# One-hots of a count matrix as half floats, those of sources made item by item

**Profiler page.** How to read it: one execution, slowest core, us unless ns; L and a number is a source line. 1 busy time by engine, 2 the same in 40 slices (tenths; PEclk the granted TensorE clock), 3 DMA queues, 4 the chain that set the end, 5 groups by cost and what they waited for, 6 DMA issues and landing times.

```text
span 2022.5 us, 26623 instructions
## 1 busy us (share of the span) xinstructions
PE 1486.6 (74%) x6327; PEld 1102.1 (54%) x6327; DVE 1295.8 (64%) x3141; ACT 795.3 (39%) x2714; POOL 537.6 (27%) x582
## 2 busy tenths in 40 slices
PE   5854556579999999577777787877504307999998
PEld 3632222257777777345555555555203205788887
DVE  7567999973443443479999999999678208211111
ACT  1222777720110110037766677776657306300000
POOL 0000000000000000377777777775005362100000
PEclk9666988989999999769999989999756758999999
DMA  4001343435676675488777777777330210899884
GB/s 166 0 8 50 163 195 163 185 139 197 234 279 236 231 277 216 129 256 248 243 239 239 236 231 239 242 239 218 119 66 33 57 49 0 162 172 168 162 162 81
DMA packets 201572, 340.19 MB, mean 168 GB/s; under 512 B 33489, under 2 KB 137179, under 8 KB 195291
## 3 DMA queue, kind: packets, MB, share of 16 engines
q1 hardware_dynamic: 165739, 225.23, 37.4%
q0 software_dynamic: 35712, 113.55, 18.5%
HBM read 236.31 MB, written 99.66 MB: 166 GB/s over the span
## 4 chain that ended last, share of the span: by engine, by line
PE 47%; DVE 29%; issue 14%; ACT 4%; DVEq 3%; POOL 2%; DMA 1%; ACTq 1%; SPq 0%; POOLq 0%
PE ps L1144 13%; PE ps L1036 12%; PE ps L1072 5%; DVE mask L1380 4%; DVE acc L1567 4%; DVE pairs L1392 4%; DVE maskT L1392 4%; PE ps L1083 3%; PE ps L1015 3%; PE ps L1019 2%; DVE maskT L1522 2%; ACT arena L829 2%; DVE pairs L1543 1%; PE ps L912 1%; POOL arena L679 1%
## 5 line engine op out<-in xcount | busy, mean ns | idle before, releaser
L679 POOL DMA_INDIRECT arena<-vq_table,srcT x416 | 417.6, 1004 | 170.3 <-issue 91.8
L829 ACT ACTIVATE arena<-arena 128x64 f32<-128x64 f32 x1664 | 398.5, 334 | 0.4
L1072 PE MATMUL ps<-aux,maskT 128*128 x832 | 245.4, 422 | 53.9 <-DVE maskT L1522 47.4
L1083 PE MATMUL ps<-arena,mask 128*128 128x260 f32 x832 | 258.0, 426 | 30.9 <-DVE acc L1567 17.5
L1144 PE MATMUL ps<-acc,arena 128*128 128x257 f32 x1250 | 271.1, 380 | 0.5 <-DVEq L1778 0.5
L1036 PE MATMUL ps<-acc,arena 128*128 128x256 f32 x1150 | 259.7, 379 | 0.0
L1144 PEld LDWEIGHTS ps<-acc,arena 128*128 128x128 f32 x1250 | 237.4, 190 | 34.2 <-DVEq L1778 0.9
L1036 PEld LDWEIGHTS ps<-acc,arena 128*128 128x128 f32 x1150 | 216.7, 190 | 48.5 <-issue 22.5
L1072 PEld LDWEIGHTS ps<-aux,maskT 128*128 128x128 f32 x832 | 162.7, 207 | 118.9 <-issue 97.9
L1083 PEld LDWEIGHTS ps<-arena,mask 128*128 128x128 f32 x832 | 163.8, 209 | 85.9 <-ACT arena L829 41.6
L668 POOL COPY arena<-stage_xT 128x256 f32<-128x256 f32 x26 | 10.4, 400 | 650.3 <-ACT stage_xT L795 649.1
(11 more groups left out here) (334 smaller groups left out, 2116.3 us busy)
## 6 DMA issues: line engine op xcount, KB each, us to landing
arena<-counts SPq DMA_DIRECT2D x96, 400.0 KB, 7.1
counts_t<-aux SPq DMA_DIRECT2D x23, 1600.0 KB, 5.2
arena<-counts_t SPq DMA_DIRECT2D x23, 1600.0 KB, 7.4
pairs<-dst_rows SPq DMA_DIRECT2D x104, 256.0 KB, 4.7
counts<-mask SPq DMA_DIRECT2D x50, 400.0 KB, 5.0
counts<-maskT SPq DMA_DIRECT2D x25, 400.0 KB, 5.2
counts<-pairs SPq DMA_DIRECT2D x25, 400.0 KB, 5.3
vq_table<-arena SPq DMA_DIRECT2D x26, 256.0 KB, 2.0
```

The lines of the kernel that those rows point to most:

```text
L679: pool.indirect_dma_start(out=slots[:, i % SLOTS, :], out_offset=None, in_=vq_table, in_offset=bass.IndirectOffsetOnAxis(ap=srcT[:, i:i + ...
L829: ins = nc.scalar.mul(rows, rows, slots[:, i % SLOTS, D + h:D + h + 1])
L1072: mm = pe.matmul(ps[:, q % 3, n * D:(n + 1) * D], maskT[:, s % 2 * QUAD + q % 2 * 2 + n, :], aux[:, bass.ds(tiles[q % 4 * 2 + n], 1), :].r ...
L1083: pe.matmul(ps[:, 3 + i % 3, 0:D + H], mask[:, i // GRP % 2, i % GRP, :], slots[:, i % SLOTS, 0:D + H], start=True, stop=True).then_inc(v_ ...
```

**Starting point.**

| | before |
|---|---|
| time, median of 3 runs (lowest to highest) | 2023.42 us (2023.06 to 2025.19) |
| the profiled execution's own time / its span | 2024.03 us / 2022.5 us |
| mean granted clock of TensorE in it, as a share of full speed | 0.875 |
| busy: TensorE matmuls / weight loads | 1486.6 us (74%) / 1102.1 us |
| busy: VectorE / ScalarE / GpSimd | 1295.8 us (64%) / 795.3 us (39%) / 537.6 us (27%) |
| L1380, one-hots of the sources, VectorE, 75 instructions | 91.2 us, mean 1217 ns |
| L1392, one-hots of the cells, VectorE, 600 instructions | 78.9 + 78.2 us, mean 317 ns |
| L998, products of the one-hots, TensorE, 600 matmuls | 76.0 + 73.2 us |
| L769 and L771, emptying of the banks, ScalarE, 200 each | 99.2 us and 100.7 us |

**Computes.**

```python
edge_index = jnp.stack([src, dst])
x = _layernorm(x + _L0_gnn_ref(x, edge_index, L0_gnn_W, L0_gnn_b), axis=-1)
x = _layernorm(x + _L1_gnn_ref(x, src, dst, ...), axis=-1)
x = _layernorm(x + _L2_gnn_ref(x, edge_index, ...), axis=-1)
x = _layernorm(x + _L3_gnn_ref(x, ..., edge_index), axis=-1)

def _L0_gnn_ref(x, edge_index, W, b):
    ...
    norm = dinv[src] * dinv[dst]
    xw = jnp.matmul(x, W)
    msg = xw[src] * norm[:, None]
    agg = jax.ops.segment_sum(msg, dst, num_segments=N)
    return jax.nn.relu(agg + b)
```

**Change tried.** All one-hots of this stage are stored as float16; they were bfloat16. The row of numbers that the cells are compared with was float16 before, and its first 128 numbers (1 to 128) now serve for the sources as well. The source one-hots of a group of eight are no longer made by one `tensor_tensor` on two broadcast operands, but by eight `tensor_scalar`, each of which compares the row of 128 numbers with one column that has a number for each partition (`low_up`, the low bits plus one, as the row begins at 1). The group's semaphore is raised after the eighth. Another stage, which counts edges earlier, keeps its bfloat16 one-hots.

```diff
-        cells = [flat.bitcast(BF16)[:, 0:4 * CELLS].rearrange("p (s c) -> p s c", s=4)[:, n, :]
+        cells = [flat.bitcast(F16)[:, 0:4 * CELLS].rearrange("p (s c) -> p s c", s=4)[:, n, :]
                  for flat in (maskT[:].rearrange("p g e -> p (g e)"), pairs[:, 0:2 * CELLS]) for n in range(4)]
         cell_row = iota_w[:].bitcast(F16)
...
+        source_row = cell_row[:, 0:P]
+        low_up = within(ring, 960, [P, NI])
         zero_b = within(ring, 2 * NW + P // 2, [P, P // 2]).bitcast(BF16)
+        zero_h = zero_b.bitcast(F16)
...
+        at_source = mask[:].rearrange("p s g d -> p (s g d)").bitcast(F16).rearrange(
+            "p (s g d) -> p s g d", s=4, g=GRP)
...
-                mm = pe.matmul(ps[:, n, 0:CELLS], zero_b, cells[0], start=True, stop=False, skip_group_check=True)
+                mm = pe.matmul(ps[:, n, 0:CELLS], zero_h, cells[0], start=True, stop=False, skip_group_check=True)
...
-                    pe.matmul(ps[:, bass.ds(bank, 1), 0:CELLS].rearrange("p a b -> p (a b)"), at_place[:, g % 4, j, :],
+                    pe.matmul(ps[:, bass.ds(bank, 1), 0:CELLS].rearrange("p a b -> p (a b)"), at_source[:, g % 4, j, :],
                               cells[i % 8], start=False, stop=False, skip_group_check=True).then_inc(built, 1)
...
+            link(v.tensor_scalar(low_up, columns[:, 0, :], 1.0, None, ALU.add))
...
             def make_low_hot(g):
 
-                shape3 = [P, GRP, P]
-                v.tensor_tensor(at_place[:, g % 4, :, :], iota_b.unsqueeze(1).to_broadcast(shape3),
-                                columns[:, 0, g * GRP:(g + 1) * GRP].unsqueeze(2).to_broadcast(shape3),
-                                ALU.is_equal).then_inc(low_hot, 1)
+                for j in range(GRP):
+                    i = g * GRP + j
+                    ins = v.tensor_scalar(at_source[:, g % 4, j, :], source_row, low_up[:, i:i + 1], None, ALU.is_equal)
+                ins.then_inc(low_hot, 1)
```

**Forecast.** The prediction took VectorE to bound the stage where the change acts. 75 groups at 0.15 us more gave 11 us, less perhaps 2 us hidden: +9 us, 2032 us, range 2021 to 2042.

**After the run.** The kernel needs nearly the same time, 0.26% more.

The changed kernel takes 2028.64 us (median of 12 runs, 2025.03 to 2034.65) against 2024.62 us (12 runs, 2022.70 to 2025.64) for the kernel before, measured beside it. The ratio is 1.0026, 95% interval 1.0016 to 1.0036: slower by a quarter of a per cent. The profiled execution took 2028.7 us with a span of 2027.2 us, 4.7 us more than the span before.

The account below looks back on a forecast made before the run.

Parts of the forecast that it names:

- The engine that sets the pace: Where the change acts, VectorE sets the pace: busy 59.37 of 60 us, against ScalarE 44.23 and TensorE 33.58.
- The price of a small compare: Source one-hots: 128-element compares with a scalar for each partition follow at 0.16 us; eight take 1.28 us instead of 1.13.
- The rival: Source compares without semaphores between them follow at about 0.10 us; a group loses 0.33 us, kernel 1998 us; faster: 0.16.
- Half floats change nothing for the cells: Cell one-hots go from bf16 to f16, both two bytes; their 0.231 us was expected not to change.
- What a slower VectorE hides: A group's 3.07 us holds 0.09 us beyond its instructions; a slower VectorE hides part, perhaps 2 us in all.
- The prediction's two terms: Over 75 groups, 0.15 us more each gives 11 us, all on the path; perhaps 2 us of it hidden.
- The sum, +9 us for the kernel: Whole kernel: 11 us more from the source compares, less perhaps 2 us hidden, giving 2032 us; slower 0.70.

**Why the prediction was right, and what it did not see.**

The change made the kernel slower, by 4.0 us (2024.6 to 2028.6 us, ratio 1.0026, interval 1.0016 to 1.0036). The main cause is VectorE's time in the stage that builds the count matrix: eight small compares with a scalar for each partition follow each other at 0.163 us and take 1.30 us, where one compare of 1024 elements held the engine for 1.13 us. The stage has 75 such groups and VectorE is busy in it nearly all the time, so the stage went from 232.5 to 240.9 us. Two runs show that the stage's loss is this time and nothing else of the change: with half floats kept and the single compare put back, the stage took 232.7 us again, and with the kernel before given one additional instruction of 0.17 us for each group, it took 241.5 us and the kernel 1.0023 times as long as before. Half of the stage's loss did not reach the kernel's time; that is taken up below.

**The engine that sets the pace: right.** The prediction read VectorE from 59.37 busy us of 60 in a stretch of this stage. Afterwards it is 59.93.

**The price of a small compare: right.** The prediction worked out 0.16 us from the cell one-hots (0.231 us for 400 elements, less 272 elements at 0.26 ns); it is 0.163 us. The records bear the slope out: 321 ns for 400 elements and 251 ns for 128 are 0.26 ns an element. A group grew by 1.30 - 1.13 = 0.17 us where 0.15 was forecast.

**The rival, that without semaphores between them these compares follow at 0.10 us: wrong.** The rival took the price from compares with a constant. With a constant in place of the scalar for each partition the same eight compares did follow at 0.103 us, and the stage took 225.1 us. The difference, 0.060 us for each instruction, is the scalar and not the semaphores: the eight have none between them in either kernel. The Trainium skill, in "VectorE: DVE Perf Modes", section "The TRN2 errata", gives a VectorE instruction 58 cycles plus its elements by the rate of its mode; with 128 elements at four a cycle that is an estimate of 90 cycles, 94 ns. From start to start, the trace comes near it with a constant (103 ns) and not with a scalar for each partition (163 ns), for which that formula has no term.

**Half floats change nothing for the cells: right.** They follow each other at (1.01 - 0.317) / 3 = 0.231 us before and (1.02 - 0.321) / 3 = 0.233 us after.

**What a slower VectorE hides: too small, 2 us forecast, 4.1 us measured.** The prediction saw that VectorE waits a little in this stage and that a slower VectorE would wait less. Groups without a wait went from 3.00 to 3.165 us, which is 74 x 0.165 = 12.2 us for the 74 distances between the 75 groups. But these distances sum to 229.2 us before and 237.3 us after; 74 x 3.00 = 222.0 and 74 x 3.165 = 234.2 leave 7.2 us and 3.1 us in which VectorE waits for TensorE to give back a cell one-hot's buffer. This is one such place in the changed kernel, on the timelines of TensorE and VectorE:

```profile
260.27 1.51 PE L1003 MATMUL ps<-maskT,mask 128*128 128x400 f16 x4 [2.97 <-DVE pairs L1398]
261.57 1.54 PE L1003 MATMUL ps<-pairs,mask 128*128 128x400 f16 x4
```

```profile
261.11 1.03 DVE L1398 TENSOR_SCALAR maskT<-iota_w,arena 128x400 f16<-128x400 f16 x4
262.15 1.32 DVE L1398 TENSOR_SCALAR pairs<-iota_w,arena 128x400 f16<-128x400 f16 x4
263.39 1.38 DVE L1387 TENSOR_SCALAR mask<-iota_w,arena 128x128 f16<-128x128 f16 x8
```

The second four cells take 1.32 us instead of 1.03. What the prediction did not look at is the clock behind these waits: TensorE's granted clock was at 0.50 of full speed (1.2 GHz) from 259.9 to 263.2 us and at 1.00 (2.4 GHz) from 263.3 to 270 us. At the lower level, where one product takes 0.54 us, they follow each other at (1.54 - 0.54) / 3 = 0.33 us, slower than VectorE's cells at 0.23 us. Nearly all of the waits (6.7 us before, 2.9 us after) lie in stretches at that level. Ahead of this one TensorE had stood idle for 2.97 us, although the first of its cells was ready at 258.3 us: from 256.9 to 259.7 us its queue read the bank numbers of the next group, with two loads, of which most are short and some three times as long (count, ns shortest/median/longest):

```profile
L995 PEldq TENSOR_LOAD <-pairs x75: 587/592/1806, 184.1 to 424.3; - x75
L998 PEldq TENSOR_LOAD <-pairs x75: 299/303/934, 188.2 to 425.5; - x75
```

Why some loads are long was not traced. A VectorE that brings its one-hots later is held up less in such a stretch. 12.2 - 4.1 = 8.1 us, of the 8.4 us by the cut of the span. The prediction's two terms, 11 us more and 2 us hidden, were both too small, and the errors partly cancel: that their sum of 9 us comes so near to the stage's 8.4 us is in part luck.

**The sum, +9 us for the kernel: its mechanism was right, and the kernel's time moved by half of it.** The step that failed is that what the stage loses would stay lost to the end. In the profiled executions the stage lost 8.4 us, the start lost 1.2 us, and the first layer's sums of neighbours 3.1 us; 8.0 us came back elsewhere, 4.0 of them in the last loop of projections. That loop has the same instructions before and after, but took 66.3 us before and 62.3 us after. It is a pipeline of TensorE, VectorE, ScalarE and GpSimd, and GpSimd adds a bias in it. With these adds left out, VectorE's sum of 128 elements takes 292 ns; with them it took 373 ns on average in the profile after and 550 ns in the one before, and each long one runs over an add and ends 0.15 us after it. The Trainium skill, in "SBUF — State Buffer", section "SBUF: two separate sides", states that VectorE with two SBUF inputs and a GpSimd instruction that reads SBUF share a pair of ports which one of them holds for a whole instruction; the trace agrees in that the long sums end behind an add and are gone when the adds are gone. The loop took 62.2 to 63.0 us in all three profiles without the adds, and 62.1 to 62.6 us in three of the five with them; the kernel before and the one with half floats and a single compare had 66.3 and 67.8 us.

The medians point the same way. Each kernel's median less its stage in the profile is 1792 us for the kernel before and 1786.6 to 1788.4 us for all the others: the changed one, the one with additional VectorE work, those with the single compare or a constant, and the three without the adds. So it is the kernel before that lies some 4 to 5 us high outside the stage, and the prediction, which started from its time, took these as given. Leaving the adds out took 4.6 us off the kernel before (2025.6 to 2021.0 us), but 0.9 us off the changed kernel and 0.3 us off the one with half floats and a single compare. Against that last one, with the adds (2019.4 us, ratio 0.9981 to the kernel before), the eight compares cost 1.0026 / 0.9981 = 1.0045, some 9 us, and without the adds 1.0038, 7.7 us: about what the stage lost.

**What stays open.** Why the loop falls into the longer order, and how many of the timed executions do so. The profile before has both orders within one execution, and the profile of the kernel with half floats and one compare had the loop at 67.8 us in an execution of 2028.2 us, while its median is 2019.4 us; so the program alone seems not to fix the order. That the last loop is the whole of these 4 to 5 us is not shown: without the adds the change costs 6.8 us and with them 4.0 us, and the intervals don't separate those two. The step to the keys, in which no add is left out, took 32.4 us in the two profiles with the long loop and 30.1 to 30.4 us in the six others, and nothing here says why. The first layer's sums of neighbours took 393.6 to 397.7 us from one profile to another with no relation to the change, and the start differs by 1 us; these were not traced further.

**What to carry to other kernels.**

Price a small VectorE instruction by its distance to the next one, (time of n in a row - record of one) / (n - 1), and do it separately for instructions with a scalar for each partition: here 0.163 us against 0.103 us with a constant at 128 elements. One instruction on 1024 elements with two broadcast operands (1.13 us) then beats eight on 128 elements each (1.30 us), though each of the eight goes through its elements about four times as fast ((0.231 - 0.163) us for 272 elements more, 0.25 ns each, against 1.13 us / 1024 = 1.1 ns). Where a kernel has a loop whose engines get in each other's way, some microseconds can come or go in that loop though the change does not touch it: cut the span at the same instructions in both profiles before explaining a total.

**What the runs showed of the hardware that was not expected.**

An f32 scalar for each partition added 0.060 us to the distance of two VectorE instructions and as much to the record of one (251 against 188 ns at 128 half floats). And in a pipelined loop GpSimd's adds stretched a VectorE instruction on two SBUF inputs from 292 ns to 550 ns on average in one profile and 373 ns in another, with the loop at 66.3 and 62.3 us. Some microseconds in which TensorE stood idle while its queue read register values went, in places, with a granted clock of 0.50 behind them: in the kernel before after the long loads at 262, 272 and 282 us, but not after those at 244 and 253 us. The products behind were then 0.33 us apart and held VectorE up.
